# Routed mixtures: the norm moved into their block on shared buffers, slot products in four column strips, two instructions reordered

## What was changed

The two stages no longer call `layernorm` ahead of the mixture; the mixture's block runs a `Norm` of its own. Its squares lie in the buffer of the lane match, its pair sums in that of the tokens. The loads of the gate weights, tables and second expert weights stand at the block's start as before, now beside the norm. Each slot product becomes four matmuls, each with 32 columns of the lane match and its own 32 PSUM partitions. On the scalar engine the exponential of the logits stands after four of the eight token copies instead of before all, and a one-column exponential follows the square root.

```diff
@@ class Norm
-    def __init__(self, st, src, dst):
+    def __init__(self, st, src, dst, square=None, pairs=None):
...
-        self.square = st.buf("square", [P, NCH, KT, CH])
-        self.pair = st.buf("channel_tiles_added", [P, NCH, CH])
-        self.pair_square = st.buf("squares_added", [P, NCH, CH])
+        self.square = st.buf("square", [P, NCH, KT, CH]) if square is None else square
+        both = st.buf("channel_tiles_added", [P, 2, NCH, CH]) if pairs is None else pairs
+        self.pair, self.pair_square = both[:, 0], both[:, 1]
@@ routed_mixture, buffers
+        warm = st.buf("warm", [P, 1])
+        norm = Norm(st, core.x, core.xn, half.rearrange("p (c k t) -> p c k t", c=NCH, k=KT),
+                    tokens_sb[:].rearrange("p n d -> p (n d)").rearrange("p (a c t) -> p a c t", a=2, c=NCH))
@@ gpsimd
                 nc.gpsimd.memset(ones[:], 1.0).then_inc(ones_set.sem, 1)
+                norm.pair_squares(pool)
@@ tensor
+                norm.means(pe)
+                norm.variances(pe)
+                norm.spreads(pe)
                 pe.wait_ge(gate_loaded.sem, gate_loaded.at(16 * n_gate_loads))
+                pe.wait_ge(norm.normed.sem, norm.normed.at(NCH))
...
-                    mm = nc.tensor.matmul(ps[:, 3, 0:2 * TILES], lane[:, c, :],
-                                          slots_in[:, c].rearrange("p v i -> p (v i)"),
-                                          start=(c == 0), stop=(c == K2 - 1))
+                    for j in range(NCH):
+                        mm = nc.tensor.matmul(ps[j * ROWS:(j + 1) * ROWS, 3, 0:2 * TILES], lane[:, c, j * ROWS:(j + 1) * ROWS],
+                                              slots_in[:, c].rearrange("p v i -> p (v i)"),
+                                              start=(c == 0), stop=(c == K2 - 1), skip_group_check=True)
@@ scalar
-                act.wait_ge(shifted.sem, shifted.at(1))
-                nc.scalar.activation(p[:], p[:], ACT.Exp).then_inc(exped.sem, 1)
+                norm.squares(act)
+                norm.deviations(act)
+                nc.scalar.activation(warm[:], core.eps[:], ACT.Exp)
                 for g in range(NT // 2):
+                    if g == 4:
+                        act.wait_ge(shifted.sem, shifted.at(1))
+                        nc.scalar.activation(p[:], p[:], ACT.Exp).then_inc(exped.sem, 1)
                     act.wait_ge(turned.sem, turned.at(g + 1))
@@ vector
+                norm.centre(dve)
+                norm.scale(dve)
                 choose()
@@ stages of layers 2 and 3
-    layernorm(core, name + "_ln", core.x, core.xn)
     routed_mixture(core, name, "swiglu", w, a["route_tables"], "top2_raw", select_bias=w["expert_bias"])
...
-    layernorm(core, name + "_ln", core.x, core.xn)
     routed_mixture(core, name, "mlp", w, a["route_tables"], "top2_eps", store=core.xn)
```

## What the kernel has to compute

```python
def _layernorm(x, axis=-1, eps=1e-05):
    m = jnp.mean(x, axis=axis, keepdims=True)
    v = jnp.var(x, axis=axis, keepdims=True)
    return (x - m) / jnp.sqrt(v + eps)
...
    def _L2_ffn_ref(x, gate_w, expert_bias, w1, w2, w3):
...
        scores = jax.nn.softmax((xf @ gate_w.T).astype(jnp.float32), axis=-1)
        _, sel = jax.lax.top_k(scores + expert_bias, TOP_K)
        top_scores = jnp.take_along_axis(scores, sel, axis=1).reshape(-1)
...
        routed = xf[token_idx] * top_scores_sorted[:, None].astype(xf.dtype)
        routed_out = _grouped_ffn(routed, w1, w2, w3, counts)   # silu(x w1) * (x w3), then w2
        out = jnp.zeros_like(xf).at[token_idx].add(routed_out)
...
    def _L3_ffn_ref(x, Wg, bg, W1, b1, W2, b2, gamma, beta):
...
        logits = xf @ Wg + bg
        w = jax.nn.softmax(logits, axis=-1)
        top_w, top_idx = jax.lax.top_k(w, K)
        top_w = top_w / (top_w.sum(axis=-1, keepdims=True) + EPS_GATE)
...
            h = jax.nn.gelu(xf @ W1[e] + b1[e], approximate=False)
            y = h @ W2[e] + b2[e]
            out = out + cw[:, e:e + 1] * y
...
    x = x + _L2_ffn_ref(_layernorm(x, axis=-1), L2_ffn_gate_w, L2_ffn_expert_bias, L2_ffn_w1, L2_ffn_w2, L2_ffn_w3)
...
    x = x + _L3_ffn_ref(_layernorm(x, axis=-1), L3_ffn_Wg, L3_ffn_bg, L3_ffn_W1, L3_ffn_b1, L3_ffn_W2, L3_ffn_b2, L3_ffn_gamma, L3_ffn_beta)
```

## The kernel as it stood

| | us |
|---|---|
| median of 3 runs | 2619.48 (2616.71 to 2630.46) |
| profiled execution, its own time | 2610.55 |
| its span in the profile | 2608.7 |

### Its profile

The page is one execution under the profiler, slowest core; times in us unless marked ns, Lnnn a source line. Parts: engine busy times, 40 slices in busy tenths (PEclk is TensorE's granted clock), DMA queues, the critical chain, the costliest instruction groups (busy, mean ns, idle before and its releaser), DMA issues. The chain is left out here.

```text
span 2608.7 us, 45066 instructions
## 1 busy us (share of the span) xinstructions
PE 2247.0 (86%) x18252; PEld 1656.9 (64%) x18252; DVE 1340.3 (51%) x1683; ACT 1033.2 (40%) x1802; POOL 480.7 (18%) x337
## 2 busy tenths in 40 slices
PE   5899979879897878986987599997899897799994
PEld 3566657667565554333365499996666665599993
DVE  3455536749585871328877422223677686311114
ACT  2566646524353443531155112121556564233331
POOL 1323220011231000001100122221444200122221
PEclk7899999969897999998999699998899998699996
DMA  7999960012000001004200566664100001455542
GB/s 218 321 319 335 330 175 1 5 62 97 25 2 20 1 13 37 1 1 106 58 1 1 209 226 217 224 223 147 44 2 2 18 1 75 184 184 181 184 146 101
DMA packets 210229, 293.21 MB, mean 112 GB/s; under 512 B 18632, under 2 KB 190296, under 8 KB 197352
## 3 DMA queue, kind: packets, MB, share of 16 engines
q1 hardware_dynamic: 202544, 269.91, 32.2%
q0 software_dynamic: 7488, 20.46, 2.3%
HBM read 209.92 MB, written 71.24 MB: 108 GB/s over the span
## 5 line engine op out<-in xcount | busy, mean ns | idle before, releaser
L2635 PE MATMUL psum<-L_ffn_tile_in,L_ffn_first 128*128 128x128 f32 x2964 | 347.3, 277 | 0.0
L2635 PEld LDWEIGHTS psum<-L_ffn_tile_in,L_ffn_first 128*128 128x128 f32 x2964 | 341.0, 194 | 0.1
L2673 PE MATMUL psum<-L_ffn_second,L_ffn_places 128*128 x1092 | 248.8, 380 | 1.2 <-DVE L_ffn_tile_out L2959 0.7
L2673 PEld LDWEIGHTS psum<-L_ffn_second,L_ffn_places 128*128 128x128 f32 x1092 | 201.7, 190 | 26.0 <-issue 2.0
L624 ACT COPY L_xattn_probsT<-psum 77x512 f32<-77x512 f32 x256 | 135.4, 577 | 81.2 <-PE psum L503 81.2
L2777 ACT ACTIVATE L_ffn_places<-psum,L_ffn_first 128x128 f32<-128x128 f32 x312 | 89.0, 368 | 189.6 <-PE psum L2635 189.6
L2597 POOL DMA_INDIRECT L_ffn_out_rows<-L_ffn_tile_out,L_ffn_put_at x78 | 77.0, 987 | 436.4 <-ACT L_ffn_tile_out L2784 223.8
L503 PE MATMUL psum<-identity,L_xattn_probs 128*77 128x128 f32 x1024 | 140.4, 281 | 16.6 <-ACT L_xattn_probsT L624 16.5
L2959 DVE TENSOR_SCALAR L_ffn_tile_out<-psum,L_ffn_slot 128x256 f32<-128x256 f32 x39 | 18.9, 484 | 248.7 <-PE psum L2673 248.7
L503 PEld LDWEIGHTS psum<-identity,L_xattn_probs 128*77 128x77 f32 x1024 | 117.0, 150 | 36.4 <-ACT L_xattn_probs L617 20.4
L1265 POOL TENSOR_TENSOR L_attn_scores<-L_attn_scores,L_attn_max 128x1024 f32<-128x1024 f32 (+1 forms) x32 | 87.7, 2750 | 230.4 <-DVE L_attn_max L1530 230.4
(11 more groups left out here) (438 smaller groups left out, 4589.2 us busy)
## 6 DMA issues: line engine op xcount, KB each, us to landing
L_ffn_first<-in_L_ffn_first SPq DMA_DIRECT2D x39, 1408.0 KB, 6.4
L_ffn_first<-in_L_ffn_first SPq DMA_DIRECT2D x39, 1028.0 KB, 4.9
rel_scores<-L_attn_by_distance SPq DMA_DIRECT2D x16, 1024.0 KB, 9.4
L_attn_scores<-rel_scores SPq DMA_DIRECT2D x16, 1024.0 KB, 7.7
rel_probs<-L_attn_probs SPq DMA_DIRECT2D x16, 1024.0 KB, 8.6
L_attn_probs_by_distance<-rel_probs SPq DMA_DIRECT2D x16, 1024.0 KB, 7.5
L_attn_lagged<-L_attn_projected SPq DMA_DIRECT2D x64, 140.0 KB, 3.2
rel_scores<-L_attn_by_distance SPq DMA_DIRECT2D x16, 512.0 KB, 8.6
```

The costliest lines, as they stand in the source:

```text
L2635: mm = nc.tensor.matmul(ps[:, bank, o:o + P], first[:, i % W1_BUFS, src[k]:src[k] + P], xT[:, i % 2, k, :], start=(k == 0), stop=(k == KT ...
L2673: mm = nc.tensor.matmul(ps[:, Y_BANK, 0:D], h[:, i % 2, m, :], second[:, bass.ds(e * (MT * D) + m * D, D)], start=(m == 0), stop=(m == MT ...
```

## On the chip

The edit saved 0.69% of the run time.

| | before | after |
|---|---|---|
| median, 17 runs each | 2619.19 us | 2599.04 us |
| lowest to highest | 2607.26 to 2630.46 us | 2595.21 to 2612.76 us |
| profiled execution, its own time | 2610.55 us | 2606.05 us |
| its span | 2608.7 us | 2604.1 us |

The ratio is 0.9931, 95% interval [0.9915, 0.9946]: 0.7% faster, about 18 us. Executions of one kernel differ by some 20 us, mostly in stages that the change doesn't touch: in the profiled execution of after, layer 2's mixture began 16.3 us later than in that of before (1436.25 against 1419.99), with the same code ahead of it.

A forecast was written before the change was run, and what follows sets the result against it. Bound by a chain through all engines (norm, gate, choice of experts, slot products, first gather), not by TensorE or transfers. Terms 7.3 - 2.5 + 4 = 9 us give 2611 us, range 2600 to 2622 us.

The forecast's parts named there:

- 7.3 us from the gate: Norm's last product to logits, layers 2 and 3: loads beside the norm cut gaps of 4.3 and 3.6 us to 0.3.
- 2.5 us given back: Slower norm, 1.3 us in layer 3 and 0.6 in layer 2, plus 0.3 us a layer for the later exponential.
- 4 us from the strips: Slot products of layers 2 and 3: four column strips save 2 us a layer.
- The likelier outcome: Whole kernel: within 0.5% at chance 0.70, against faster by over 0.5% at 0.24.
- the price of the strips: Slot products: four strips replacing one 0.218 us record cost between 0.13 and 0.225 us; 2 us a layer taken as saved.
- its better case: Slot products: strips overlap down to the moving columns, 0.13 us for four, saving 5.6 us a layer.
- the worse case: Slot products: all of the strips' time scales with the clock, 0.225 us for four, and nothing is won.
- The sum: Whole kernel: 7.3 - 2.5 + 4 = 9 us saved, so 2611 us.
- the two idle times of TensorE: Before the logits TensorE sits 6.82 us in layer 2 against 5.71 us, from which layer 2's gap was put at 4.3 us.
- The norm: Norm in the mixture's block, one square root after all four chunks: costs 1.3 us in layer 3, 0.6 us in layer 2.
- The exponential: Logits' exponential, moved later: costs 0.3 us a layer, as a token copy stands before it.
- The rival: Slot products: four times the instructions cost 0.3 us a wave, 19.2 us a layer instead of 13.9; ends near 2625 us.

## Review

### Why the direction was right and the size half of what was measured

**The main cause** of the 0.7% is the split of the slot products into column strips. With the strips alone put into the kernel before, the ratio was 0.9932 [0.9909, 0.9955], that of the whole change; the change without them gave 1.0003 [0.9978, 1.0028]. It works in two ways. The products themselves fell from 13.94 us to 7.23 and 6.65 us in the two layers, 14.0 us in all. And they lift TensorE's clock from 1.2 to 2.4 GHz before they end, which layer 3's unchanged bias products inherit: 14.02 us became 9.42 us, 4.6 us more. Together that is 18.6 us, against about 18 us measured. (The two stages were 22.8 us shorter in the one traced execution after than in the one before; single executions differ by several us.)

**What was forecast.** 2611 us (2600 to 2622) from 2619.48 us, most likely within 0.5%, as 7.3 us from the gate, 2.5 us given back, 4 us from the strips. Measured were 2599.0 us against 2619.2 us, 0.7% faster with an interval of 0.5 to 0.9%. The direction was right. The size was half of it: the median lies 1 us below the range, and the ratio applied to 2619.48 us gives 2601.4 us, at its fast end. The likelier outcome was put on the wrong side of 0.5%.

**The step that failed: the price of the strips.** The forecast took 2 us a layer for the strips; the products gave 6.7 and 7.3 us. It had set 0.218 us for a whole record at half clock against 0.112 us for a set of four strips in another product of the kernel before, took that second row for one at full clock, and so feared 0.225 us a set at half clock. The row was misread. The granted clock there was 0.50, and 10 us later, at 1.00, the same product started its 32 records in 0.50 us, 0.063 us a set (kernel before):

```profile
708.90:709.90 1.00, 0.93 (x35) 0.50 0.00 0
718.50:719.10 0.60, 0.60 (x37) 1.00 0.00 0
```
```profile
718.56 0.68 PE L3231 MATMUL psum<-L_attn_v_by_angle,L_attn_qk 128*32 128x68 f32 x32
719.06 0.66 PE L3231 MATMUL psum<-L_attn_v_by_angle,L_attn_k_complement 128*32 128x68 f32 x32
```

So 0.112 us was already the price at half clock, with 68 moving columns; for 78 columns that makes an estimate of 0.128 us. This is what the strips took at 1.2 GHz (172 records in 5.50 us with the clock at 0.50), and what the forecast held for its better case, 0.13 us or 5.6 us a layer. Read at its own clock, the row gave no ground for the worse case.

What the whole product is bound by could be read in the trace of before: sixteen records with a single moving column, with the clock at 0.50 too, took as long for each as those with 78.

```profile
1429.74 3.57 PE L218 MATMUL psum<-mean_weights,L_ffn_ln_squares_added 128*128 128x1 f32 x16 [0.26 <-POOL L_ffn_ln_squares_added L248]
```

That is 0.22 us a record with 1 column and 0.218 us with 78: the load of 128 weight columns sets the pace, and the moving columns hide behind it. The Trainium skill (TensorE: Matmul & The Clock Gate, section LDWEIGHTS (loading the stationary operand)) has the time of a load scale with the number of weight columns; these rows fit that, since 128 weight columns set one pace for 1 and for 78 moving columns, but they do not test the scaling. The Trainium skill (TensorEngine Tiling (Array Packing), Key Properties) says that tiles of the array can load weights and multiply in parallel; two strips of 64 columns, which took 7.13 us for the same work in layer 3, agree.

**The step that was missing: the clock.** The sum held the clock fixed at 0.50 through slot and bias products, as before's rows have it. In every profiled run with strips, of two or of four, the clock rose within the slot products of layer 3, and the bias products took 8.75 to 9.42 us. In every run with whole products it stayed at or fell back to 0.50, and they took 14.0 us. Where extra matmuls had lifted the clock before whole products, these kept it for 2.4 us of 11.86. At 0.128 us a set, the price at half clock, 64 sets would take 8.2 us. So of the 14.0 us some 11.5 us (2 x (13.94 - 64 x 0.128)) come from the overlap and 2.5 us from the clock. This split is an estimate worked out from those rows, not measured.

**The gate: right in its place, absent from the total.** The forecast had 7.3 us for the wait on gate weights and bias between the norm's last product and the logits. (Its 4.3 us for layer 2 is right, 1438.92 to 1443.24; the two idle times of TensorE that it reasoned from would have given 4.7.) That gap went from 4.3 and 3.6 us to 0.14 us, 7.7 us in all. With the loads held back until the norm was done, inside the same block, it was 3.99 and 3.35 us again: it was the arrival of the transfers, not the boundary between blocks. But the change without the strips shortened the two stages by only 1.6 and 1.2 us. The norm gave back 0.2 us in layer 2 and 1.1 us in layer 3; the forecast had 0.6 and 1.3. From logits to slot products the chain took 2.4 us longer in layer 2, 29.98 against 27.60 us, and 0.2 us in layer 3, and layer 3's tile loop 1.0 us more. Of the 2.4 us, 1.0 us is the later exponential, as told next. The other 1.4 us lie in the logits and the transposes behind them, 6.35 against 4.91 us up to the vector engine's copy of the turned logits. In the run with the strips alone, whose code up to that point is that of before, this took 5.83 us, so it may be how the executions fell; that stays open.

**The exponential** was forecast to cost 0.3 us a layer because a token copy stands ahead of it. In layer 2 it waited 0.39 us behind its input, and 0.04 us with the old order: that part was right. A second part was missing. With the old order put back into the changed kernel, TensorE idled 2.65 us instead of 4.42 us before the routing matmuls, and ran the first of them in 0.46 us at 2.4 GHz instead of 0.77 us at 1.2 GHz; the chain there took 1.42 us instead of 2.04. So the later exponential cost about 1.0 us in layer 2 and 0.7 us in layer 3.

**The rival**, slower strips at 0.3 us a set and 19.2 us a layer, did not happen: 0.128 us a set at half clock, 7.23 and 6.65 us a layer.

### What to carry to other kernels

Where a product has fewer moving columns than weight columns, look for another product in the trace with the same weights' width and hardly any moving columns; if both take the same time, the weight load is the bound, and two column strips are enough to overlap it. Read the granted clock beside every row that a price is taken from; here one row read at the wrong clock made 2 us a layer out of 5.6. Read it in the stretch behind a changed product too: work that nobody changed can get faster or slower with it, as the bias products and the routing matmuls did here. A wait taken off a chain is worth what the stage's length says, not what the gap says.

### What the hardware did that was not expected

TensorE can be busy for long and stay at the low clock. Whole slot products and then bias products with 8 weight rows filled 27.9 us without a break at 1.2 GHz; with the same work in strips the clock rose about 3 to 6 us after the products began, in both layers of every profiled run that had them. The clock fell again some 5 us into the 8-row bias products, with TensorE busy throughout. What in the strips raises it was not separated.

The Trainium skill (TensorE: Matmul & The Clock Gate, Part 3) says that weight loads overlap running matmuls only where the row groups differ. Here all strips use the same 128 rows and differ in columns alone, and a set of four still took 0.128 us at the low clock against 0.218 us for the one load of 128 columns; the measurement decides.
